# Norm of the next block split around the softmax of the second layer's attention

**Trace summary.** The page is one execution under the profiler, slowest core; times in us unless marked ns, Lnnn a source line. Parts: engine busy times, 40 slices in busy tenths (PEclk is TensorE's granted clock), DMA queues, the critical chain, the costliest instruction groups (busy, mean ns, idle before and its releaser), DMA issues.

```text
span 3731.2 us, 39445 instructions
## 1 busy us (share of the span) xinstructions
PE 3519.6 (94%) x11906; PEld 1917.9 (51%) x11906; DVE 3013.1 (81%) x4951; ACT 1753.0 (47%) x2744; POOL 641.6 (17%) x596
## 2 busy tenths in 40 slices
PE   8999999899999998899999999999999999999887
PEld 4666565544444444443444788655455455455343
DVE  8898988797979797889889876688388388388797
ACT  5877786632333322343443311255155155155297
POOL 2424242243433210133421100000000000000000
PEclk8999999999999999999999999999999999999998
DMA  4323241524342321433444410221021022021000
GB/s 152 120 80 136 69 147 60 197 88 147 98 155 93 135 90 60 176 139 112 149 149 146 158 43 23 103 70 60 21 73 66 21 70 70 20 70 64 31 12 34
DMA packets 91271, 345.83 MB, mean 93 GB/s; under 512 B 11841, under 2 KB 20161, under 8 KB 77793
## 3 DMA queue, kind: packets, MB, share of 16 engines
q1 hardware_dynamic: 61552, 226.90, 17.1%
q0 software_dynamic: 29552, 116.94, 9.3%
HBM read 280.88 MB, written 62.91 MB: 92 GB/s over the span
## 4 chain that ended last, share of the span: by engine, by line
PE 56%; DVE 22%; issue 11%; ACT 6%; DMA 3%; POOL 0%; DVEq 0%; ACTq 0%; POOLq 0%; SPq 0%
PE ps L1192 34%; PE ps L1580 6%; PE ps L1278 3%; PE ps L1411 3%; PE ps L1570 3%; DVE room L1745 2%; PE ps L1463 2%; DVE room L1749 2%; DMA room<-bc_scratch 2%; PE ps L1265 2%; DVE room L1753 1%; DVE stat L1709 1%; DMA kv_stash<-room 1%; DVE stat L2284 1%; DVE room L2280 1%
## 5 line engine op out<-in xcount | busy, mean ns | idle before, releaser
L1192 PE MATMUL ps<-lnT,room 128*128 128x512 f32 x2240 | 990.1, 598 | 22.8 <-DVE room L1967 14.7
L1192 PEld LDWEIGHTS ps<-lnT,room 128*128 128x128 f32 x2240 | 427.5, 192 | 569.2 <-issue 532.5
L1192 PE MATMUL ps<-room 128*128 128x512 f32 (+2 forms) x1824 | 675.8, 526 | 42.8 <-ACT room L1117 17.6
L675 POOL TENSOR_TENSOR idle<-idle 128x1 f32<-128x1 f32 x268 | 465.6, 1737 | 1265.5 <-ACT room L860 431.9
L1192 PEld LDWEIGHTS ps<-room 128*128 128x128 f32 (+1 forms) x1824 | 290.9, 164 | 405.4 <-issue 261.7
L1411 PE MATMUL ps<-room 128*128 128x512 f32 x864 | 377.9, 595 | 6.9 <-DVE room L1919 6.9
L787 ACT ACTIVATE room<-room,small 128x511 f32<-128x511 f32 x256 | 163.6, 710 | 367.8 <-DVE room L1749 367.7
L1815 DVE TENSOR_TENSOR_SCAN room<-room 128x2048 f32<-128x2048 f32 x64 | 283.1, 4424 | 19.6 <-ACT room L850 14.6
L1749 DVE TENSOR_TENSOR_SCAN room<-room 128x2048 f32<-128x2048 f32 x64 | 283.3, 4427 | 6.0 <-DVE room L1745 0.9
L1411 PEld LDWEIGHTS ps<-room 128*128 128x128 f32 x864 | 164.2, 191 | 213.0 <-issue 207.6
L1091 ACT ACTIVATE room<-ps,stat 128x512 f32<-128x512 f32 x256 | 199.0, 777 | 136.2 <-DVE stat L2226 136.2
(11 more groups left out here) (285 smaller groups left out, 5074.9 us busy)
## 6 DMA issues: line engine op xcount, KB each, us to landing
room<-in_ffn SPq DMA_DIRECT2D x16, 2048.0 KB, 10.5
room<-bc_scratch POOLq DMA_DIRECT2D x128, 256.0 KB, 3.6
room<-kv_stash SPq DMA_DIRECT2D x64, 512.0 KB, 3.3
kv_stash<-room POOLq DMA_DIRECT2D x96, 256.0 KB, 2.5
room<-stash POOLq DMA_DIRECT2D x24, 1024.0 KB, 5.3
room<-in_ffn SPq DMA_DIRECT2D x20, 1024.0 KB, 5.3
room<-in_ffn SPq DMA_DIRECT2D x24, 768.0 KB, 5.4
room<-in_ffn SPq DMA_DIRECT2D x12, 1536.0 KB, 8.2
```

What stands on the lines that cost most here:

```text
L675: nc.gpsimd.tensor_tensor(idle[:, :], idle[:, :], idle[:, :], ALU.add).then_inc(zeros_added, 1)
L1192: last = nc.tensor.matmul(out, lhsT, rhs, start=(i == 0), stop=(i == len(parts) - 1))
```

**Timings so far.**

| | before |
|---|---|
| median of 3 runs | 3724.23 us (3723.33 to 3727.91) |
| the profiled execution | 3732.76 us, span 3731.2 us |
| TensorE busy | 3519.6 us (94%) |
| VectorE busy | 3013.1 us (81%) |
| ScalarE busy | 1753.0 us (47%) |
| 1467 to 1492 us (inside the attention), busy of 25 | TensorE 24.02, VectorE 24.16, ScalarE 8.17 |
| 1518 to 1545 us (its end), busy of 27 | TensorE 15.60, VectorE 23.50, ScalarE 2.06 |

**Computes.**

```python
def _layernorm(x, axis=-1, eps=1e-05):
    m = jnp.mean(x, axis=axis, keepdims=True)
    v = jnp.var(x, axis=axis, keepdims=True)
    return (x - m) / jnp.sqrt(v + eps)
...
    def _L1_xattn_ref(teacher_logits, teacher_features, Wq, bq, Wk, bk):
        query = jnp.einsum('bnc,dc->bnd', teacher_features, Wq) + bq
        key = jnp.einsum('bnc,dc->bnd', teacher_features, Wk) + bk
        energy = jnp.einsum('bnd,bmd->bnm', query, key)
        attention = jax.nn.softmax(energy, axis=-1)
        return jnp.einsum('bln,bmn->blm', teacher_logits, attention)
...
    def _L1_ffn_ref(x, gate_w, up_w, down_w, gate_s, up_s, down_s):
        g = jnp.einsum('th,ih->ti', xf, gate_w) * gate_s
        u = jnp.einsum('th,ih->ti', xf, up_w) * up_s
        hdn = jax.nn.silu(g) * u
        out = jnp.einsum('ti,hi->th', hdn, down_w) * down_s
...
    x = x + jnp.tanh(g_xattn[1]) * _L1_xattn_ref(_layernorm(x, axis=-1), ctx_1024, ...)
    x = x + jnp.tanh(g_ffn[1]) * _L1_ffn_ref(_layernorm(x, axis=-1), ...)
```

**Patch.** The norm is cut into `ln_roots` (mean, variance, reciprocal root: 4 statistics over a tile each, and short operations on 4 columns) and `ln_rows` (4 operations over a tile each, which write `ln`). In the attention the roots of the next norm are computed ahead of the row maxima of b, its rows behind the scaling of P(b). For the last batch the next norm is that of batch 0 of the feed-forward behind it, which had stood at the start of that stage.

```diff
--- before.py
+++ after.py
@@ -1702,7 +1702,7 @@
                     link(v.tensor_scalar(sq, out, out, half, ALU.mult, ALU.mult))
                     link(v.scalar_tensor_tensor(out=out, in0=sq, scalar=1.5, in1=out, op0=ALU.add, op1=ALU.mult))
 
-            def layernorm(stage, b):
+            def ln_roots(b):
 
                 st, mv, var, rs, tmp = stat[:, 0:24], stat[:, 24:32], stat[:, 32:36], stat[:, 36:40], stat[:, 40:48]
                 for t in range(NT):
@@ -1715,6 +1715,9 @@
                 link(v.tensor_scalar(var, mv.rearrange("p (t c) -> p t c", c=2)[:, :, 1], EPS, None, ALU.add))
                 rsqrt(rs, var, NT, tmp)
 
+            def ln_rows(stage, b):
+
+                mv, rs = stat[:, 24:32], stat[:, 36:40]
                 if stage in LNT:
                     dve.wait_ge(tr_done, (b + B * LNT[stage]) * NK)
                 elif stage:
@@ -1723,6 +1726,10 @@
                     last = v.tensor_scalar(ln3[:, t, :], x_tile(b, t), mv[:, 2 * t:2 * t + 1], rs[:, t:t + 1],
                                            ALU.subtract, ALU.mult)
                 last.then_inc(ln_ready, 1)
+
+            def layernorm(stage, b):
+                ln_roots(b)
+                ln_rows(stage, b)
 
             LN_LINKS = 3 + 11
 
@@ -1942,8 +1949,6 @@
                     v.tensor_scalar(f_ds, rows_sb[s], tg(stage), None, ALU.mult)
 
                 v.memset(t3(s_dA, NE)[:, :, 0:1], 0.0)
-                if s:
-                    layernorm(stage, 0)
 
                 def body(b, last):
                     t = 0
@@ -2081,15 +2086,17 @@
                 neg, total, inv = stat[:, 64:68], stat[:, 68:72], stat[:, 72:76]
 
                 def softmax(b):
+
+                    after = (stage, b + 1) if b + 1 < B else (stage + 1, 0)
+                    ln_roots(after[1])
                     for t in range(NT):
                         dve.wait_ge(a_e, b * NT + (t + 1))
                         v.tensor_reduce(neg[:, t:t + 1], ps[:, t, :], AX.X, ALU.max, negate=True).then_inc(a_max, 1)
-                    if b + 1 < B:
-                        layernorm(stage, b + 1)
                     for t in range(NT):
                         dve.wait_ge(a_exp, b * NT + (t + 1))
                         link(v.reciprocal(inv[:, t:t + 1], total[:, t:t + 1]))
                         v.tensor_scalar(P3[:, t, :], P3[:, t, :], inv[:, t:t + 1], None, ALU.mult).then_inc(a_P_ready, 1)
+                    ln_rows(*after)
 
                 def round_early(i):
```

**Forecast.** The prediction took TensorE and VectorE as almost full in the attention and the feed-forward as paced by VectorE's scan chain, which starts with loads. Its first product 10.4 us earlier gave 3724.2 - 10.4 = 3713.8, predicted as 3714 us, range 3707 to 3721.

**Outcome.** New time over old: 0.9981, so close to no change.

Over 20 runs each, the changed kernel took 3721.55 us (3710.32 to 3731.14) and the kernel before 3728.25 us (3723.33 to 3733.90). The ratio is 0.9981, with a 95% interval of 0.9974 to 0.9987: the change gains about 7 us, between 4.8 and 9.7. The profiled execution of the changed kernel was its fastest run, 3710.32 us (span 3708.7 us), so its span is not compared with that of before. What follows is read in distances inside a trace. The attention's first product on TensorE starts at 1416.72 us after the change and at 1419.38 us before; "from the attention's start" means from there.

What follows compares the result with a forecast made beforehand.

Steps and rivals of the forecast that it cites:

- The last additions to x end 5.9 us earlier: At the attention's end, the last additions were summed to end near 1531.6 us instead of 1537.5, 5.9 us won.
- The early lead: At the attention's front, the second batch's scores come about 8 us sooner; this lead was to shrink later.
- TensorE starts the feed-forward 13.5 us earlier, perhaps at the higher clock: Behind the last additions, TensorE can begin near 1531.8 us instead of 1545.36, as the norm no longer stands there.
- The first scan product comes 10.4 us earlier, held back by its loads: In the feed-forward, VectorE's first scan product comes at 1549 us instead of 1559.42, when DMA traffic ends; loads move only 5.9.
- Later stages keep the 10.4 us: Behind the feed-forward's first scan product, later stages keep the 10.4 us won, taking the kernel from 3724.2 to 3713.8 us.
- The starting point: The whole kernel's time before the change, 3724.2 us, from which the forecast took 10.4 us.
- The way to slower: In two full attention batches, statistics hold back P 5.3 us each, and shifted loads collide with stores: 3733 us; slower, chance 0.03.

**Why the prediction was right in its mechanism and wrong in its size.**

The times meant here are from the first product of the attention on TensorE, in two traces of each kernel unless said.

- **The last additions to x end 5.9 us earlier: right.** They ended at 118.1 and 117.9 us before, and at 110.6 and 112.5 us after, 5.3 to 7.5 us earlier. The early lead of 9.2 us, won because the first P no longer waits behind a norm, shrank as forecast: TensorE waits 3.44 us for the additions of batch 2 ahead of the last P.V, against 1.61 us before, and 7.5 us of the lead were left there.
- **TensorE starts the feed-forward 13.5 us earlier, perhaps at the higher clock: right.** It started at 126.0 and 125.7 us before and at 110.6 and 112.6 us after, and was granted 1.00 instead of a mean of 0.72 in its first stretch; it had been idle for 0.91 us ahead of it, and for 10.14 us before the change. The higher clock there did not make the gain: with the feed-forward's norm left at the boundary it was again low (0.68), and the kernel took 3721.19 us.
- **The first scan product comes 10.4 us earlier, held back by its loads: right.** It stood at 140.0 and 139.7 us before and at 129.3 and 130.8 us after, where it waits 7.79 and 7.29 us for a 256 KB load queued behind three of 1024 KB.
- **Later stages keep the 10.4 us, so the whole kernel gains 10.4: this is the step that failed, in its size.** The whole kernel gained 6.7 us (interval 4.8 to 9.7). Why is open, for what the runs show does not agree. The traces show nothing lost: the stage behind the feed-forward starts 12.6 to 16.3 us earlier after the change, and from the last norm of the third layer's first stage to the last instruction two traces of the kernel before took 1662.6 and 1660.2 us, two of the changed one 1660.5 and 1664.1. With both kernels cut behind the second layer the gain was 11.6 us, cut behind the third 14.8 us, but in their profiled executions 8.6 and 4.2 us of the difference lay ahead of the attention, in identical code. That the fourth layer takes the gain back is therefore not shown. A whole kernel spreads over 10 to 20 us from run to run (among 20 runs of the changed one the mean granted clock was 0.980 in the fastest, of 3710.32 us, and 0.975 in the slowest, of 3731.14), and of the four traced executions the two of before were 2.2 and 4.5 us slower than the median of their kernel, the two of the changed kernel 11.2 us faster and 2.6 us slower than the median of theirs.
- **The starting point.** 10.4 us were taken from a median of 3 runs, 3724.23 us; 20 runs of the same kernel gave 3728.25. From there the same sum is 3717.9 us. Of the 7.7 us between the forecast of 3713.8 and the measured 3721.55, 4.0 are the starting point and 3.7 the size of the gain; without the first, the time would have lain inside the range of 3707 to 3721.
- **The way to slower**, statistics that hold back P in the full batches, costs nothing in the end: the additions of the first and the second batch stand 25.5 us apart with either order, as VectorE has the same work between them.

The main cause of the measured gain is that the scan on VectorE inside the feed-forward, whose batches are paced by VectorE and a load (first products of the first two batches 122.0 and 122.5 us apart after the change, 124.65 and 124.4 before), starts 7 to 11 us earlier, because the attention ahead of it ends earlier. The split inside the attention brings this alone, as far as runs that spread by 15 us can tell. With only the attention's own norms split and the feed-forward's norm left behind the last x, the first scan product came at 132.5 us and the kernel took 3721.19 us against 3728.35, the whole of the gain. With only the feed-forward's norm moved into the attention, the kernel took 3731.54 us, no gain: the 7.3 us of norm went into a VectorE that was full, TensorE then waited 8.81 us ahead of the last P.V, started the feed-forward at 126.0 us as before, and the scan's loads were issued later, so that the first product came at 143.7 us. And with the whole change and only one small load of the scan issued ahead of a large one, the product came at 127.3 us and the kernel took 3715.49 us, while TensorE's start of the feed-forward stayed at 112.2 us. Set beside each other, the first scan product at 143.7, 140, 132.5, 130, 127.3 us goes with 3731.5, 3728.3, 3721.2, 3721.9 and 3715.5 us; TensorE's start of the feed-forward, at 126.0, 126.0, 118.0, 111.6 and 112.2 us, does not order the last three. The medians of 132.5 and 130 us are not to be told apart, nor those of 143.7 and 140. Against before, the product moved by 7.4 us and the time by 7.2 with the attention's own norms alone, and by 12.5 and 12.9 us with the small load first, whose later stages are those of the whole change; the whole change stands out, with 9.8 us and 6.2 to 6.7.

**What to carry to other kernels.**

Work moved off a stage boundary into an engine that is full comes back as a wait inside the stage; look at which engine is idle in the slices it is moved into, not only at the wait that it ends. At a boundary ask what the next stage's longest chain starts from, here loads issued by another engine when the last output is done, and put the load that the first instruction needs at the head of its queue. Where a kernel spreads by 0.3%, a gain of 0.2% needs many runs as its base: here the median of 3 runs was 4.0 us below that of 20. Both kernels cut behind the stage in question show that a gain is there, but its size is to be read from distances inside several traces, as part of the difference of two executions can lie ahead of the change.

**What the runs showed of the hardware.**

A 256 KB load issued at 1529.77 us behind three of 1024 KB on the same queue, beside the weights of the feed-forward on another, was waited for until 1546.04 us, 16.3 us; issued ahead of the third large one it was waited for 13.0 us (1531.72 to 1544.70). The DMA share was 1.00 at 419 GB/s in the 13 us between 1527 and 1540 us.

The clock of TensorE differed between executions at the same place. In the first batch of the attention, where TensorE had waited 1.4 us and then three times about 0.27 us in each of four traces of kernels with the attention's norms split, the granted clock was 1.00 over the next 8 us in two of them, and 0.79 in the other two, where eight products took 4.84 and 4.86 us instead of 3.60.

Identical instructions ahead of the attention took between 1416.72 and 1424.45 us in two executions of the changed kernel, more than the whole gain of the change.
